# Four edits to a fused attention and mixture-of-experts kernel: memory of the front, mixing of the heads by batch, output projection in three passes, gates multiplied on GpSimd

## Chip, cores, metric

One core of one Trainium2 chip. The metric is device time in microseconds (us) of one execution; lower is better. Engines are called PE (TensorE), ACT (ScalarE), DVE (VectorE), POOL (GpSimd) and SP (SyncE, here a DMA queue).

## The reference

`x` is 4 sequences of 512 tokens with 512 features, in float32. With `xn` its layer norm, the result is `x + attention(xn) + experts(xn)`.

```python
x = conv1d(xn, conv_w, 3 taps) + conv_b          # 512 -> 3*128
q, k, v = split(x)                               # blocks of 128 tokens
qh, kh, vh = q@wq + bq, k@wk + bk, v@wv + bv     # 16 heads of 64
p = softmax(causal(qh * scale @ kh.T))           # inside each 128-token block
o = (p @ vh) @ wo + bo                           # mix the heads: 1024 -> 128
attention = o @ proj_w + proj_b                  # widen: 128 -> 512
experts = sum over the top 2 of 8 experts of gate * (silu(xn@w1) * (xn@w3)) @ w2   # 800 hidden
```

## The kernel before

The kernel has three stages, each a block of programs for the five engines, which meet at the end of a block.

**Front.** It normalises 16 tiles of 128 rows in five groups (`norm`, DVE), transposes them (`transpose_x`, PE), splits each transposed tile into a high and a low part in the fp32r format (`hi_x` on ACT, `lo_x` on DVE) and runs the convolution as 12 units (4 batches by q, k, v). A unit is 12 products, each as three fp32r matmuls (`three_passes`: high by high, high by low, low by high), written in 3 parts of 4 products; `p` numbers the 36 parts. The convolution's weights `cw` are split in the same way by `hi_cw` and `lo_cw`, one for each of q, k, v. Between parts PE does the router's matmuls and transposes at places written out by hand. The order of ACT's and DVE's work is written out by hand too, and each engine takes its list strictly in order. DVE computes the routing; POOL scatters the rows to their experts with 32 indirect DMAs; SP stores the convolved units 3 to 11 (`store_qkv`) through a buffer `staged`, loads the first expert's raw weights (`first_raw`), and writes eight rows of zeros.

**Experts.** 39 tiles of 128 rows, each with an up and a down projection in three passes. SP loads the weights, POOL splits them.

**Back.** 32 steps `g` (4 batches, 2 halves of 8 heads, 4 token blocks). In step `g` PE does `values(g)`, sometimes `mix` or `widen`, `scores(g+3)`, `transpose_p(g+1)` and three projections (`project`, numbered `p`, 96 in all, 20 of them ahead of step 0 and none after step 25). DVE masks and takes the row maxima (`mask_scores`, `max_scores`, for `g+3`), copies half of the transposed probabilities (`pT_copy`), inverts the row sums (`inverse(g+2)`), copies K and V projections (`kv_copy`) and adds the result (`finish`). ACT does eight exponentials a step (`exps(g+2)` in two halves), `oT_copy`, its half of `pT_copy`, Q copies, and `weigh`. POOL scales the probabilities (`scale(g+2)`, after `inverse(g+2)`), gathers expert rows (`gather`) and adds them (`add`): one (tile, k) unit a step, 32 in all.

`mix(n)` is 8 plain fp32 matmuls of 128 columns for one of 16 token tiles, `widen(n)` one plain fp32 matmul of 512 columns a step later. Both use bank 2, which the projections use too. For the first three batches a `mix` stands in steps 5, 7, 9, 11, 13, ... 27 and a `widen` in the step behind it.

## Time and profile before

| what | value |
|---|---|
| median of 3 runs | 973.74 us (973.11 to 974.23) |
| the profiled execution's own time | 973.49 us |
| its span, first to last instruction | 971.5 us |
| PE matmul busy | 908.1 us, 93% |
| DVE, ACT, POOL busy | 380.2, 317.0, 406.1 us |
| mean granted TensorE clock | 0.984 |

"Busy" is the share of the span in which an instruction of the engine was running; matmuls overlap one another, so their mean duration is longer than the distance between two starts. In the timeline a row gives the start, the time, the engine, the line, what it writes and reads and how many instructions are merged; a bracket says how long the engine was idle before it and what ended that.

### The profile page before, as it was taken

The page shows a single profiled execution, that of the slowest core. Times are in us where ns is not written, and L with a number is a line of the kernel's source. Part 1 is how long each engine was busy: PE and PEld are TensorE (multiplying, and loading weights), DVE is VectorE, ACT ScalarE, POOL GpSimd, SP SyncE. Part 2 cuts the span into 40 slices and gives each one's busy share as a digit, 9 for nine tenths or more (in the row PEclk, how much of TensorE's full clock was granted, in tenths as well). Part 3 has the DMA queues.
Part 4 walks back from the last instruction along what each step waited for, and adds up shares of the span by engine and source line. Part 5 has one row for each costly group of instructions (what it writes and reads, how often), then busy time and mean ns, then how long its engine had stood idle before and what let it go on. Part 6 is the DMA issues. An engine that isn't in the chain of part 4 may idle for free. (4 is left out here: it accounts for less than half of the span.)

```text
span 971.5 us, 17302 instructions
## 1 busy us (share of the span) xinstructions
PE 908.1 (93%) x5448; PEld 798.6 (82%) x5449; DVE 380.2 (39%) x753; ACT 317.0 (33%) x905; POOL 406.1 (42%) x258
## 2 busy tenths in 40 slices
PE   4899985999999999999999999999987999999986
PEld 3688865999999999999999999999966877777765
DVE  7556205222222222222322222222226766666662
ACT  2221005111211211211121121121115987778774
POOL 1002732906706607639049092400001666556564
PEclk9999996999999999999999999999999999999999
DMA  7002982523513513525225252511100142422222
GB/s 293 1 1 100 413 323 93 171 108 103 170 43 113 166 37 119 164 66 162 88 67 173 75 167 94 192 65 35 32 22 23 34 131 77 138 70 85 69 69 95
DMA packets 37349, 108.01 MB, mean 111 GB/s; under 512 B 4544, under 2 KB 5568, under 8 KB 37312
## 3 DMA queue, kind: packets, MB, share of 16 engines
q1 hardware_dynamic: 19760, 65.57, 19.6%
q0 software_dynamic: 6320, 21.50, 6.8%
q10 hardware_dynamic: 11232, 20.45, 6.5%
q8 instruction: 23, 0.38, 0.2%
q14 instruction: 14, 0.11, 0.0%
HBM read 77.62 MB, written 29.88 MB: 111 GB/s over the span
## 5 line engine op out<-in xcount | busy, mean ns | idle before, releaser
L64 PE MATMUL bank<-whi,xTh 128*128 x624 | 218.5, 350 | 4.4 <-DVE xTl L934 4.4
L66 PE MATMUL bank<-whi,xTl 128*128 x624 | 215.6, 346 | 0.0
L65 PE MATMUL bank<-wlo,xTh 128*128 x624 | 214.4, 344 | 0.0
L875 ACT ACTIVATE silu<-bank 128x384 f32<-128x384 f32 x78 | 39.4, 505 | 442.1 <-PE bank L66 442.1
L687 POOL CAST whi<-shared 128x1536 fp32r<-128x1536 f32 (+2 forms) x49 | 67.5, 1377 | 229.2 <-PE bank L818 196.6
L694 POOL TENSOR_TENSOR wlo<-shared,whi 128x1536 fp32r<-128x1536 f32 (+1 forms) x42 | 150.9, 3592 | 3.4
L64 PEld LDWEIGHTS bank<-whi,xTh 128*128 128x128 f32 x624 | 118.4, 190 | 6.8 <-issue 5.0
L65 PEld LDWEIGHTS bank<-wlo,xTh 128*128 128x128 f32 x624 | 118.3, 190 | 2.6
L66 PEld LDWEIGHTS bank<-whi,xTl 128*128 128x128 f32 x624 | 117.9, 189 | 0.4
L929 DVE TENSOR_TENSOR act<-silu,bank 128x384 f32<-128x384 f32 x78 | 42.9, 550 | 163.1 <-PE bank L805 163.1
L1236 ACT ACTIVATE s<-s,nmax 128x128 f32<-128x128 f32 x256 | 99.2, 391 | 12.0 <-DVE nmax L1315 11.8
L1078 POOL TENSOR_TENSOR s<-s,rinv 128x1024 f32<-128x1024 f32 x32 | 60.7, 1898 | 92.2 <-DVE rinv L1319 92.1
L64 PE MATMUL bank<-whi,aTh 128*128 x234 | 96.0, 410 | 3.1 <-DVE aTh L944 3.1
L66 PE MATMUL bank<-whi,aTl 128*128 x234 | 92.9, 397 | 0.0
L65 PE MATMUL bank<-wlo,aTh 128*128 x234 | 92.9, 397 | 0.0
L1063 POOL DMA_INDIRECT ye<-expert_rows,y_slot x32 | 31.9, 996 | 105.7 <-DMA expert_rows<-ysb 101.0
L952 DVE TENSOR_TENSOR ysb<-bank,pjb 128x512 f32<-128x512 f32 x39 | 27.0, 692 | 122.9 <-PE bank L818 122.9
L296 POOL DMA_INDIRECT dispatched_rows<-xb,slot x32 | 31.6, 987 | 96.2 <-DVE padrowi L602 86.8
L64 PE MATMUL bank<-xT,cw 128*128 128x512 f32 x144 | 59.0, 410 | 7.8 <-DVE cw L510 7.8
L1308 DVE TENSOR_TENSOR s<-bank,mask 128x512 f32<-128x512 f32 x64 | 41.2, 686 | 53.6 <-PE bank L1137 53.6
L65 PE MATMUL bank<-xT,cw 128*128 128x512 f32 x144 | 57.9, 402 | 0.0
L66 PE MATMUL bank<-xT,cw 128*128 128x512 f32 x144 | 57.8, 401 | 0.0
(188 smaller groups left out, 1444.8 us busy)
## 6 DMA issues: line engine op xcount, KB each, us to landing
shared<-in_experts SPq DMA_DIRECT2D x28, 768.0 KB, 4.4
shared<-in_experts SPq DMA_DIRECT2D x14, 832.0 KB, 4.5
xrow<-dispatched_rows ACTq DMA_DIRECT2D x39, 256.0 KB, 2.6
expert_rows<-ysb ACTq DMA_DIRECT2D x39, 256.0 KB, 2.0
qkv_parts<-staged SPq DMA_DIRECT2D x9, 512.0 KB, 5.7
qkv<-qkv_parts POOLq DMA_DIRECT2D x3, 1536.0 KB, 7.7
res<-in_x SPq DMA_DIRECT2D x16, 256.0 KB
out<-res SPq DMA_DIRECT2D x16, 256.0 KB, 2.0
```

The source lines that it names most:

```text
L64: nc.tensor.matmul(out, hi, rhi, start=first, stop=False)
L65: nc.tensor.matmul(out, hi, rlo, start=False, stop=False)
L66: return nc.tensor.matmul(out, lo, rhi, start=False, stop=last)
L296: g.indirect_dma_start(xg_d[:, :], bass.IndirectOffsetOnAxis(ap=slot[:, k, i:i + 1].bitcast(U32), axis=0), xb[:, i, :], None).then_inc(sen ...
L687: return eng.activation(dst, src, ACT.Copy) if eng is nc.scalar else eng.tensor_copy(dst, src)
L694: return eng.tensor_tensor((wlo if i < NPC - 1 else whi)[rows, at], source(i, half, rows), whi[rows, at].bitcast(F32), ALU.subtract)
L875: s.activation(silu[:, f0:f0 + f], (hA1, hB1)[part][:, 0:f], ACT.Silu).then_inc((siluA, siluB)[part], 1)
L929: v.tensor_tensor(act[:, f0:f0 + f], silu[:, f0:f0 + f], (hA3, hB3)[part][:, 0:f], ALU.mult)\
L1063: g.indirect_dma_start(ye[:, n % 2, k, :], None, y_d[:, :], bass.IndirectOffsetOnAxis(ap=y_slot[:, k, n:n + 1].bitcast(U32), axis=0))\
L1078: g.tensor_tensor(s[:, st % RINGS], s[:, st % RINGS], rinv[:, st % 2, :].unsqueeze(2).to_broadcast([P, GH, P]), ALU.mult).then_inc(p_scale ...
L1236: last = sc.activation(s[:, st % RINGS, j, :], s[:, st % RINGS, j, :], ACT.Exp, bias=nmax[:, st % RINGS, j:j + 1], accum_out=rsum[:, st % ...
L1308: last = v.tensor_tensor(s[:, st % RINGS, par * GP:(par + 1) * GP, :], banks[S_BANKS[par]][:].rearrange("p (j k) -> p j k", j=GP), mask[:] ...
```

## The change

- **Memory of the front.** `staged` shrinks from six units to two, taken in turn by the unit number; a third user of one half has to wait until the store before it has landed. `xT1` leaves the region into which `first_raw` is loaded, so that SP issues those loads as soon as `cw` is split. `cw` becomes three tensors. The waits for the stores move from POOL to ACT, ahead of its fifth split in the experts' block.
- **Orders in the front.** `hi_cw(0)`/`lo_cw(0)` stand behind two tiles rather than four; `hi_cw(2)`/`lo_cw(2)` stand ahead of tiles 6 and 7 and of `norm(3)`; `norm(4)` stands behind tiles 10 and 11; PE's router matmuls and transposes move by about one part, `ranks` by one.
- **Start of the back.** `transpose_p(0)` stands ahead of `scores(2)`; DVE and ACT take their copies, maxima and exponentials in another order.
- **Mix.** One batch at once, 8 matmuls of 512 columns, in steps 9, 17 and 25, into the bank of `values`; ACT and DVE split the result into a high and a low part. The last batch is mixed in two halves of 256 columns, spread over the last steps.
- **Widen.** Three fp32r passes rather than one plain fp32 matmul, in steps 10 to 13, 18 to 21, 26 to 29, and four in the tail. `values` of the next step waits until `finish` has read the bank.
- **Gates.** `weigh` on ACT is gone; POOL multiplies the gathered rows by the gate inside `add`. Units start in step 4, one a step, and two a step from step 28.

```diff
-S_BANKS, PT_BANKS, PV_BANK, FILL_BANKS, OUT_BANK = (0, 1), (4, 5), 6, (3, 7, 2), 2
+S_BANKS, PT_BANKS, PV_BANK, FILL_BANKS = (0, 1), (4, 5), 6, (3, 7, 2)
...
+        middle = Placed(nc, base + 4 * PIECE_AT[FIRST], quarter[2])
+        xT2, xT0 = middle("xT2", [P, 2, DC, LP], F32R), middle("xT0", [P, 2, DC, LP], F32R)
+        staged = middle("staged", [P, 2, 2, LEN], F32R)
+        rest = Placed(nc, quarter[2], quarter[3] - UNIT)
+        xT1 = rest("xT1", [P, 2, DC, LP], F32R)
...
+        late = Placed(nc, quarter[3] - UNIT, end)
+        cw2, cw0, cw1 = (late(f"cw{n}", [P, 2, NJ, W], F32R) for n in (2, 0, 1))
+        cw = (cw0, cw1, cw2)
+        xb = late("xb", [P, NT, DM])
...
-            return t["qkv0"] if b == 0 else staged[:, b % 2]
+        def converted(u):
+            return t["qkv0"][:, u] if u < PROJ else staged[:, u % 2]
...
                 sp.wait_ge(conv_hi, u + 1)
                 sp.wait_ge(conv_lo, u + 1)
-                sp.dma_start(qkv_d[b, n], staged[:, b % 2, n].bitcast(F32)).then_inc(t["qkv_stored"][b], 16)
-
-            for u in range(PROJ, 2 * PROJ):
-                store_qkv(u)
+                sp.dma_start(qkv_d[u // PROJ, u % PROJ], staged[:, u % 2].bitcast(F32)).then_inc(t["qkv_stored"][u % 2], 16)
+
             sp.wait_ge(cw_lo, PROJ)
             for i in range(FIRST):
                 at = slice(PIECE_AT[i], PIECE_AT[i + 1])
                 sp.dma_start(t["first_raw"][:, at], experts[0, :, at]).then_inc(t["first_loaded"], 16)
+            for u in range(PROJ, 4):
+                store_qkv(u)
 
             sp.wait_ge(routed, 1)
             for e in range(NE):
                 r = sp.value_load(padrowi[0:1, e:e + 1], min_val=0, max_val=DUMP - P)
                 sp.dma_start(xg_d[bass.ds(r, P), :], zrow[:]).then_inc(zero_sent, 16)
-            for u in range(2 * PROJ, UNITS):
+            for u in range(4, UNITS):
...
             for p in range(UNITS * PARTS):
                 if p == 3:
-                    router(0)
-                if p == 4:
                     transpose_x(4)
                     transpose_x(5)
-                if p == 5:
+                if p == 4:
+                    router(0)
                     transpose_x(6)
                     transpose_x(7)
+                if p == 6:
                     transpose_logits(0)
                 if p == 7:
...
+                if p == 10:
                     transpose_logits(1)
-                if p == 10:
-                    router(2)
                     transpose_x(12)
                     transpose_x(13)
                 if p == 11:
+                    router(2)
                     transpose_x(14)
                     transpose_x(15)
-                    transpose_logits(2)
                 if p == 12:
                     router(3)
+                    transpose_logits(2)
                 if p == 13:
                     transpose_logits(3)
-                if p == 17:
+                if p == 16:
                     ranks()
...
+                if u >= PROJ + 2:
+                    a.wait_ge(t["qkv_stored"][u % 2], 16 * ((u - PROJ) // 2))
...
             deviations(1)
-            for i in range(TPB):
-                hi_x(i)
+            hi_x(0)
+            hi_x(1)
             hi_cw(0)
+            hi_x(2)
+            hi_x(3)
             a.wait_ge(gate_loaded, 16)
             a.wait_ge(zeroed, 1)
             s.activation(g128[:, :, 0:NE], gTf[:], ACT.Copy).then_inc(g_hi, 1)
@@ -439,24 +445,26 @@
             hi_cw(1)
             a.wait_ge(columns_loaded, 16)
             hi_conv(0)
-            copy_lT(0)
             hi_x(4)
             hi_x(5)
-            deviations(3)
+            hi_cw(2)
             hi_x(6)
             hi_x(7)
-            hi_cw(2)
+            copy_lT(0)
+            deviations(3)
             hi_conv(1)
-            copy_lT(1)
             hi_x(8)
             hi_x(9)
-            deviations(4)
+            copy_lT(1)
             hi_x(10)
...
             norm(1)
-            for i in range(TPB):
-                lo_x(i)
+            lo_x(0)
+            lo_x(1)
             lo_cw(0)
+            lo_x(2)
+            lo_x(3)
             d.wait_ge(g_hi, 1)
             v.tensor_tensor(g128[:, :, NE:2 * NE], gTf[:], g128[:, :, 0:NE].bitcast(F32), ALU.subtract).then_inc(g_lo, 1)
             norm(2)
             lo_cw(1)
-            lo_conv(0)
             lo_x(4)
             lo_x(5)
-            norm(3)
+            lo_conv(0)
+            lo_cw(2)
             lo_x(6)
             lo_x(7)
-            lo_cw(2)
+            norm(3)
             lo_conv(1)
             lo_x(8)
             lo_x(9)
-            norm(4)
             lo_x(10)
             lo_x(11)
+            norm(4)
...
+                if i == 4:
+                    a.wait_ge(t["qkv_stored"][0], 16 * 4)
+                    a.wait_ge(t["qkv_stored"][1], 16 * 5)
...
-        def wo_step(n):
-            return 8 * (n // TPB) + 5 + 2 * (n % TPB) if n < 3 * TPB else STEPS - 3 + n % TPB
-
-        def at_step(g):
-            wo = [n for n in range(NT) if wo_step(n) == g]
-            outs = [n for n in range(NT) if wo_step(n) + 1 == g]
-            return (wo or [None])[0], (outs or [None])[0]
+
+        LAST = BATCH - 1
+        HALF = LEN // 2
+
+        def mixed_at(g):
+            return (g - 9) // 8 if g >= 9 and (g - 9) % 8 == 0 and (g - 9) // 8 < LAST else None
+
+        def widened_at(g):
+            b, k = (g - 10) // 8, (g - 10) % 8
+            return b * TPB + k if g >= 10 and k < TPB and b < LAST else None
+
+
+        def added_at(g):
+            units = range(max(g - 4, 0), g - 3) if g < 28 else range(2 * g - 32, 2 * g - 30)
+            return [(u // TOPK, u % TOPK) for u in units]
...
             def add(n, k):
+                pool.wait_ge(gathered[n % 2][k], 16 * (n // 2 + 1))
+                g.tensor_scalar(ye[:, n % 2, k, :], ye[:, n % 2, k, :], gates[:, k, n:n + 1], None, ALU.mult).then_inc(weighed, 1)
                 pool.wait_ge(weighed, 2 * n + k + 1)
...
                 if st + 2 < STEPS:
                     scale(st + 2)
-                if n + 1 < NT:
-                    gather(n + 1, k)
-                add(n, k)
+                for n, k in added_at(st):
+                    if n + 1 < NT:
+                        gather(n + 1, k)
+                    add(n, k)
...
+                if mixed_at(st - 1) is not None:
+                    pe.wait_ge(att_hi, mixed_at(st - 1) + 1)
+                    pe.wait_ge(att_lo, mixed_at(st - 1) + 1)
+                if widened_at(st - 1) is not None:
+                    pe.wait_ge(out_ready, widened_at(st - 1) + 1)
...
-            def mix(n):
-                b, k = n // TPB, n % TPB
-                pe.wait_ge(oT_ready, 8 * b + TPB + k + 1)
-                if n <= 3 * TPB:
-                    last_triple(wo_step(n) - 1)
-                if 1 <= n <= 3 * TPB:
-                    pe.wait_ge(out_ready, n)
-                for c in range(HP):
-                    last = nc.tensor.matmul(banks[OUT_BANK][:, 0:P], wo_s[:, c, :], oT[b % 2][:, c, k * P:(k + 1) * P],
+            def mix(part, chunks, cols):
+                b = min(part, LAST)
+                for c in chunks:
+                    last = nc.tensor.matmul(banks[mix_bank(part)][:, cols], wo_s[:, c, :], oT[b % 2][:, c, cols],
                                             start=c == 0, stop=c == HP - 1)
-                last.then_inc(wo_done, 1)
+                return last
...
-                nc.tensor.matmul(banks[out_bank(n)][:], att[:, n % 2, :], pj_s[:], start=True, stop=True).then_inc(out_done, 1)
+                pe.wait_ge(att_hi, min(n // TPB, LAST) + 1 + n // (LAST * TPB + 2))
+                pe.wait_ge(att_lo, min(n // TPB, LAST) + 1 + n // (LAST * TPB + 2))
+                tok = slice(n % TPB * P, (n % TPB + 1) * P)
+                three_passes(nc, banks[out_bank(n)][:], att[:, 0, tok], att[:, 1, tok], pj[:, 0, :], pj[:, 1, :])\
+                    .then_inc(out_done, 1)
...
-            for p in range(2 * GP + 2, TRIPLES + 2):
-                project(p)
-            scores(2)
-            for p in range(TRIPLES + 2, AHEAD - 3):
+            for p in range(2 * GP + 2, AHEAD - 4):
                 project(p)
             transpose_p(0)
-            for p in range(AHEAD - 3, AHEAD):
+            scores(2)
+            for p in range(AHEAD - 4, AHEAD):
                 project(p)
             for g in range(STEPS):
-                wo, outs = at_step(g)
                 values(g)
-                if outs is not None:
-                    widen(outs)
-                if wo is not None:
-                    mix(wo)
+                if g == STEPS - 1:
+                    widen(LAST * TPB)
+                    pe.wait_ge(masked, STEPS)
+                    widen(LAST * TPB + 1)
                 if g + 3 < STEPS:
                     scores(g + 3)
                 if g + 1 < STEPS:
                     transpose_p(g + 1)
+                if mixed_at(g) is not None:
+                    pe.wait_ge(oT_ready, g + 1)
+                    mix(mixed_at(g), range(HP), slice(0, LEN)).then_inc(wo_done, 1)
+                if widened_at(g) is not None:
+                    if widened_at(g) == 0:
+                        pe.wait_ge(pj_hi, 1)
+                        pe.wait_ge(pj_lo, 1)
+                    pe.wait_ge(oT_ready, g + 1)
+                    widen(widened_at(g))
                 for place in range(3):
                     if triple_at(g, place) is not None:
                         project(triple_at(g, place))
+                if g == STEPS - 3:
+                    pe.wait_ge(v_ready, HALVES * TPB)
+                    mix(LAST, range(GP), mix_columns(LAST))
+                    mix(LAST + 1, range(GP), mix_columns(LAST + 1))
+                if g == STEPS - 2:
+                    pe.wait_ge(oT_ready, STEPS - 2)
+                    mix(LAST, range(GP, HP), mix_columns(LAST)).then_inc(wo_done, 1)
+            pe.wait_ge(oT_ready, STEPS)
+            mix(LAST + 1, range(GP, HP), mix_columns(LAST + 1)).then_inc(wo_done, 1)
             widen(NT - 2)
-            mix(NT - 1)
             widen(NT - 1)
...
+            def mixed_hi(part):
+                a.wait_ge(wo_done, part + 1)
+                cols = mix_columns(part)
+                sc.activation(att[:, 0, cols], banks[mix_bank(part)][:, cols], ACT.Identity, bias=t["bos"]).then_inc(att_hi, 1)
...
                 q_copy(p)
             exps(0, 0)
             exps(0, 1)
             q_copy(TRIPLES)
+            q_copy(TRIPLES + 2)
             exps(1, 0)
-            for p in range(TRIPLES + 1, AHEAD - 1):
-                q_copy(p)
+            pT_copy(0)
             exps(1, 1)
-            pT_copy(0)
+            q_copy(TRIPLES + 4)
+            q_copy(TRIPLES + 6)
             for g in range(STEPS):
-                wo = at_step(g)[0]
                 q_copy(triple_at(g - 1, 2))
                 if g + 2 < STEPS:
                     exps(g + 2, 0)
                 oT_copy(g)
                 if g + 2 < STEPS:
                     exps(g + 2, 1)
-                if wo is not None:
-                    mixed(wo)
                 if g + 1 < STEPS:
                     pT_copy(g + 1)
-                weigh(g // 2, g % 2)
+                if g == 5:
+                    sc.activation(pj[:, 0, :], pj_s[:], ACT.Copy).then_inc(pj_hi, 1)
+                if mixed_at(g) is not None:
+                    mixed_hi(mixed_at(g))
+                if g == STEPS - 2:
+                    mixed_hi(LAST)
                 q_copy(triple_at(g, 0))
                 q_copy(triple_at(g, 1))
-            mixed(NT - 1)
+            mixed_hi(LAST + 1)
...
+                v.scalar_tensor_tensor(att[:, 1, cols], banks[mix_bank(part)][:, cols], t["bos"],
+                                       att[:, 0, cols].bitcast(F32), ALU.add, ALU.subtract).then_inc(att_lo, 1)
...
             kv_copy(2 * GP + 1)
             mask_scores(1)
+            kv_copy(2 * GP + 2)
+            inverse(0)
+            kv_copy(2 * GP + 3)
             max_scores(1)
-            for p in range(2 * GP + 2, TRIPLES + 2):
-                kv_copy(p)
-            inverse(0)
+            kv_copy(TRIPLES + 1)
+            kv_copy(TRIPLES + 3)
+            pT_copy(0)
             mask_scores(2)
-            for p in range(TRIPLES + 2, AHEAD - 3):
-                kv_copy(p)
+            inverse(1)
+            kv_copy(TRIPLES + 5)
             max_scores(2)
-            pT_copy(0)
-            inverse(1)
-            kv_copy(AHEAD - 3)
             for g in range(STEPS):
-                outs = at_step(g)[1]
                 kv_copy(triple_at(g - 1, 1))
                 kv_copy(triple_at(g - 1, 2))
-                if outs is not None:
-                    finish(outs)
                 if g + 3 < STEPS:
                     mask_scores(g + 3)
                 if g + 1 < STEPS:
                     pT_copy(g + 1)
                 if g + 2 < STEPS:
                     inverse(g + 2)
+                if widened_at(g) is not None:
+                    finish(widened_at(g))
                 if g + 3 < STEPS:
                     max_scores(g + 3)
+                if g == 5:
+                    d.wait_ge(pj_hi, 1)
+                    v.tensor_tensor(pj[:, 1, :], pj_s[:], pj[:, 0, :].bitcast(F32), ALU.subtract).then_inc(pj_lo, 1)
+                if mixed_at(g) is not None:
+                    mixed_lo(mixed_at(g))
+                if g == STEPS - 2:
+                    mixed_lo(LAST)
                 kv_copy(triple_at(g, 0))
+            for n in range(LAST * TPB, LAST * TPB + 2):
+                finish(n)
+            mixed_lo(LAST + 1)
             finish(NT - 2)
```

## Rows read from the trace of the kernel before

**Rows 1.** The page's first part: busy time and share of an engine, instructions.
```profile
PE 908.1 (93%) x5448; PEld 798.6 (82%) x5449; DVE 380.2 (39%) x753; ACT 317.0 (33%) x905; POOL 406.1 (42%) x258
```
**Rows 2.** Waits of PE: waiting line, releaser: us in total, times, longest.
```profile
PE bank L783 <- DMA xrow<-dispatched_rows: 10.6, 1, 10.6
```
**Rows 3.** Timeline, start of the front, DVE.
```profile
12.54 1.28 DVE L505 TENSOR_TENSOR xT<-bank,xT 128x512 fp32r<-128x512 f32 x2
...
16.23 1.76 DVE L510 TENSOR_TENSOR cw<-cwf,cw 128x1536 fp32r<-128x1536 f32 x1 [0.68 <-ACT cw L414]
```
**Rows 4.** Timeline, PE around the third unit of the convolution.
```profile
37.96 0.39 PE L65 MATMUL bank<-xT,cw 128*128 128x512 f32 x1
...
40.26 0.40 PE L66 MATMUL bank<-xT,cw 128*128 128x512 f32 x1
44.53 0.50 PE L64 MATMUL bank<-xT,cw 128*128 128x512 f32 x1 [3.87 <-DVE cw L510]
...
48.74 0.39 PE L66 MATMUL bank<-xT,cw 128*128 128x512 f32 x1
```
**Rows 5.** Timeline, DVE: first and last operation of `norm(4)`.
```profile
53.33 2.46 DVE L484 BATCH_NORM_STATS2 stats<-xb 128x6 f32<-128x512 f32 x4
...
57.90 1.92 DVE L498 TENSOR_SCALAR xb<-xb,mv,rstd 128x512 f32<-128x512 f32 x4
```
**Rows 6.** Timeline of SP's DMA issues: the eight zero rows.
```profile
98.07 11.61 SPq L263 DMA_DIRECT2D dispatched_rows<-zrow  x8
```
**Rows 7.** Timeline, PE, start of the back; L1157 is `values`, here g=0 and 1.
```profile
740.44 0.50 PE L64 MATMUL bank<-qkv,pw 128*128 128x512 f32 x1 [1.93 <-DVE vh L1299]
...
741.33 1.88 PE L1137 MATMUL bank<-qk 64*128 64x128 f32 x16
...
751.47 1.69 PE L1157 MATMUL bank<-pT,vh 128*64 128x128 f32 x16 [2.18 <-ACT pT L1243]
...
758.26 1.09 PE L1157 MATMUL bank<-pT,vh 128*64 128x128 f32 x16
```
**Rows 8.** Timeline, PE, `values` of g=3, 4, 11, 12; `widen` (L1184) and `scores` of g=10.
```profile
768.70 1.09 PE L1157 MATMUL bank<-pT,vh 128*64 128x128 f32 x16
...
773.91 1.09 PE L1157 MATMUL bank<-pT,vh 128*64 128x128 f32 x16
...
818.04 1.10 PE L1184 MATMUL bank<-pj_s,att 128*128 128x512 f32 x2 [0.41 <-DVE qk L1303]
819.07 1.16 PE L1137 MATMUL bank<-qk 64*128 64x128 f32 x16
...
823.27 1.09 PE L1157 MATMUL bank<-pT,vh 128*64 128x128 f32 x16
...
830.46 1.09 PE L1157 MATMUL bank<-pT,vh 128*64 128x128 f32 x16
```
**Rows 9.** PE's `widen` matmuls: duration min/median/max, first and last start.
```profile
L1184 PE MATMUL bank<-pj_s,att x32: 592/630/697, 789.2 to 967.7; 128*128 128x512 f32 x32
```
**Rows 10.** Groups by line and shape: count, busy us, mean ns, idle before.
```profile
L1236 ACT ACTIVATE s<-s,nmax 128x128 f32<-128x128 f32 x256 | 99.2, 391 | 12.0 <-DVE nmax L1315 11.8
...
L1078 POOL TENSOR_TENSOR s<-s,rinv 128x1024 f32<-128x1024 f32 x32 | 60.7, 1898 | 92.2 <-DVE rinv L1319 92.1
...
L1074 POOL TENSOR_TENSOR res<-res,ye 128x512 f32<-128x512 f32 x32 | 41.1, 1286 | 6.3 <-ACT ye L1254 5.8
...
L1315 DVE TENSOR_REDUCE nmax<-s 128x8 f32<-128x1024 f32 x32 | 37.5, 1171 | 0.1
...
L1063 POOL DMA_INDIRECT ye<-expert_rows,y_slot x32 | 31.9, 996 | 105.7 <-DMA expert_rows<-ysb 101.0 <-issue 0.6
...
L687 POOL CAST whi<-shared 96x512 fp32r<-96x512 f32 x7 | 4.3, 612 | 0.0
```
**Rows 11.** Timeline of the tail: `values` of g=26; the last `finish`.
```profile
930.88 1.09 PE L1157 MATMUL bank<-pT,vh 128*64 128x128 f32 x16 [0.31 <-DVE pT L1323]
...
968.30 0.69 DVE L1328 TENSOR_TENSOR res<-bank,res 128x512 f32<-128x512 f32 x1 [2.67 <-PE bank L1184]
```

90 lines of the change are left out of this document (35 added, 55 removed).

## The prediction

> **What bounds the kernel now.** I read the page first: PE is busy 93% of the span, the next engine 42% [rows 1]. A share of 93% does not say that every microsecond is needed, so I went on to PE's waits: the longest single one, 10.6 us, is at the start of the experts' block, for rows that come back from memory [rows 2]. Nothing in the change touches it, nor the experts' loop, where PE has no wait. So only the front and the back can change, and I read both in the timeline, PE against the engine that it waits for.
>
> **Front, three terms.** (1) The first product waits for `lo_cw(0)`, which ends at 16.23+1.76 = 17.99 [rows 3]. In the new order it follows two `lo_x`, and two more come behind it: 12.54 + 1.28 + 1.76 + 1.28 = 16.86 [rows 3]. That is **-1.1**. (2) Before the third unit PE stands idle for 3.87 us, released by `lo_cw(2)`, which sat behind `norm(3)` and two tiles [rows 4]. Now it is ahead of them: carried forward it ends near 32, and PE reaches that unit near 39: **-3.9**. (3) After that pause PE ran slowly: from 37.96 to 40.26 ten passes took 2.30 us, 0.23 each, while the eleven from 44.53 to 48.74 took 4.21 us where 11 x 0.23 = 2.53 would do [rows 4]. Those are the two levels of the clock, and the lower one came after the engine had stood idle: **-1.6**. Against this, `norm(4)` now stands behind tiles 10 and 11. From its first operation to its first normalised row it needs 4.57 + a quarter of 1.92, 5.1 us [rows 5]. Carrying the DVE's list forward, it starts near 50.7, the row is there at 55.8, and PE asks for it at part 10, near 55: **+0.8** (0 to 1.3). Front: **-5.8**, bounds -4.2 (the clock falls all the same) to -6.6.
>
> What I cost at nothing there: unit 6 may not overwrite its half of `staged` until unit 4 is stored, and SP issues that store behind the eight zero rows, 11.6 us [rows 6]. Routing ends near 82, so the store lands near 98, and ACT's copy of unit 6 slips from 93 to 98. Behind it only the later copies queue; PE needs that bank again for unit 9, near 110. If that cover of 12 us were gone, each microsecond of store would be one on the path. The earlier `first_raw` loads and earlier routing help nobody: PE still ends the front. ACT's new wait in the experts' block is for stores that landed during the 10.6 us of rows 2.
>
> **Start of the back.** PE lost 1.93 us before projection 13 (a DVE copy that stood behind `max_scores(1)`), then ran at the lower clock (`scores` 1.88 against 1.16 [rows 7, 8], and as much again in the projections), then waited 2.18 us for ACT's `pT_copy(0)`, and step 0 took 758.26-751.47 = 6.79 [rows 7] against 5.21 for a full one [rows 8]. In the new order the DVE copy is ahead of the maximum, `pT_copy(0)` is ahead of the second four exponentials and `transpose_p(0)` ahead of `scores(2)`. Carried forward, PE waits about 0.8 us for projection 13 and otherwise follows its queue. Saved: 1.1 + 1.4 + 2.2 + 1.6 = **-6.3**. Low end -4.5, if a low clock remains after the 0.8.
>
> **The middle, step 1 to step 26.** It took 930.88-758.26 = 172.6 us [rows 7, 11]. A step without `mix` or `widen` takes 773.91-768.70 = 5.21 [rows 8], with everything that ACT does now. New: 14 such steps, 72.9. A `widen` is three passes, 3 x 0.23 and a little, 0.75; eight of those steps, 8 x 5.96 = 47.7. The `mix` of a batch is eight plain fp32 matmuls of 512 columns, a shape that stands in the trace as `widen`: alone, one takes 819.07-818.04 = 1.03 from start to start [rows 8]; its two instructions last 0.63 each [rows 9], and if a plain one overlaps the next as an fp32r one does (0.40 long, 0.23 apart [rows 4]), they are 0.46 apart, 0.9 a pair. So a batch costs 7.3 (7.1 to 8.2); four old `mix` steps cost 4 x (830.46-823.27-5.21) = 7.9 [rows 8]. Steps 9 and 17: 2 x 12.5 = 25.0. Step 25 has one projection instead of three, so `values(26)` waits for the low part of the mix, about 1.65 after the matmuls (two copies of 512 columns, one behind the other, with gaps): 2.95+7.3+1.65 = 11.9. Sum 157.5: **-15.1** (-12 to -16). The gain is thus not in the columns, which are as many as before, but in the waits that the shared bank 2 brought (0.41 in the step of [rows 8]) and in `widen`, 0.75 for 1.03.
>
> Does another engine become the bound in a step of 5.21? ACT loses `weigh`. DVE's loop exponentials, inverse, (finish), maximum, exponentials is 8 x 0.39 + 1.17 + about 0.9 for the small ones = 5.2, and 5.9 with `finish` in it [rows 10]: level with PE. POOL has scale 1.90, gather 1.00 and add 1.29 [rows 10], with gaps about 4.4; the gate multiply comes on top. The trace has none on POOL. Below it lies a copy of 512 columns, 0.61; above it the add of two tensors, 1.29 [rows 10]. It reads one tensor and a column, so it is nearer the copy: I take **0.75**. That makes 5.25, and since `scale` ends about 1.1 us ahead of the transposes that need it, nothing is lost.
>
> The Trainium skill, "GPSIMD Engine Reference", section 4.1, calls one-input work on this engine roughly line-rate and two-input work about twice VectorE's time; its section 8 adds that GpSimd shares its SBUF interfaces with VectorE, with contention when VectorE reads two SBUF inputs. The first agrees with the copy and the add in rows 10; the second speaks against the move, and no row before isolates it. If it held here the price would move to that of the second rival below.
>
> **The tail.** From `values(26)` to the end it is 971.5-930.88 = 40.6 [rows 11]. PE alone would get faster. But POOL now starts its units four steps late and does two a step from step 28. A unit is 1.00+0.75+1.29 and gaps, 3.2 us; without a gather 2.1. `scale(30)` can start 5.0 into step 28, which begins 10.8 after `values(26)` (5.1 and 5.7: exponentials, inverse, finish, maximum in a ring). From there POOL is never idle: scale 1.9, two units 6.4, scale 1.9, four units 12.8, the last two 4.2, together 27.2. Then `finish` 0.8 and the 971.5-968.99 = 2.5 that follow it [rows 11]. End: 10.8+5.0+27.2+0.8+2.5 = 46.3, **+5.7**. In the same frame PE and DVE alone would end 7 us sooner.
>
> **Sum.** -5.8-6.3-15.1+5.7 = -21.5 on the span, 971.5 to 950.0. Outside the span the profiled execution had 973.49-971.5 = 2.0; it stood 0.25 below the median. I say **952 us**.
>
> **Rivals.** *The clock and the lump cost more.* Low clock stays at both pauses (+1.6, +1.8) or a lone matmul's 1.03 holds for the mix (+0.9 x 3.5 = 3.3): about 956. For it: 0.8 us pauses remain in both places. Against: they are less than half of the two that the low clock followed (3.87 and 1.93).
> *The multiply costs as much as the add*, 1.29. POOL needs 5.8 in steps of 5.21: 11 such steps lose 0.6 each less the slack of 1.1 in each of three runs, +3.3; in the tail eight units lose 0.54, +4.4. About 960.
> *POOL bounds everything, slower than before.* Same places: middle 11 x (w-0.75) - 3.3 + 8 x (w-1.45), tail 8 x (w-0.75). This passes 21.5 at w near 1.95; at w = 2.5 it is +38, 990. For it only that no row shows the operation; against, every one-tensor row of POOL.
> *The tail's POOL queue is hidden anyway*, or units run at the bare copy's price: -1.3 to -7, 943 to 951.
> *The change doesn't do what it says in the front*: a late store or load restores the stall, +5.5, 957.5.
>
> **Chances.** Forecast (948 to 955) 0.46; clock and lump 0.2; dear multiply 0.14; hidden tail 0.1; front stall back 0.05; slower 0.03, with 0.02 for no net gain. Range 944 to 961 leaves out under 2 in 10. A difference under 0.2%, 2 us, can't be told from none. Faster 0.95, same 0.01, slower 0.04.
>
> **What would show it.** Right: no wait of PE in the third unit, none before `values(0)`; steps of 5.2 and 6.0; mix lumps near 7.3; POOL's multiply near 0.75; in the tail `finish` waiting for POOL's add, and POOL without a gap. Wrong: a POOL multiply above 1, PE's clock low again near 40 or 741, `values` waiting for `finish`, transposes waiting for `scale`.

## The result, and the profile after

The kernel after takes **963.0 us** (median of four runs, 962.46 to 963.44), the kernel before 973.99 beside it (four runs, 973.11 to 975.67). The ratio is 0.9885, 95% interval 0.9868 to 0.9902. The forecast was 952.0, range 944 to 961: faster, as said, but by about half of what was said, and outside the range by 2.0. The profiled execution of the kernel after has a span of 960.7 us against 971.5.

The first view is the page's first part, to be held against [rows 1]:

```profile
PE 900.0 (94%) x5288; PEld 786.9 (82%) x5289; DVE 384.9 (40%) x759; ACT 293.5 (31%) x863; POOL 456.4 (48%) x290
```

PE lost only 8 us of busy time and POOL gained 50. The page's chain that ended last says where that matters; its shares are of the span:

```profile
POOL 16%; issue 5%; PE 3%; ACT 1%; DVE 1%; POOLq 0%; DVEq 0%
POOL ye L1096 5%; POOL res L1103 4%; POOL s L1107 3%; POOL ye L1090 3%; ACT s L1267 1%; PE bank L64 1%; PE bank L1160 1%; PE bank L65 1%; PE bank L66 1%; PE bank L1167 0%; PE bank L1185 0%; POOL qkv L1112 0%; POOLq L993 0%; DVE s L1339 0%; DVE nmax L1346 0%
```

L1096 is the multiply by the gate, and it leads. The answer for that line (duration in ns, min/median/max, first and last start) gives the price that the prediction had to bound, for a tile whose add is 1.29 and whose copy (on 96 partitions) is 0.61 in [rows 10]:

```profile
L1096 POOL TENSOR_SCALAR ye<-ye,gates x32: 1562/1584/1594, 767.6 to 954.5; 128x512 f32<-128x512 f32 x32
```

**1.58 us**, not 0.75. The timeline of POOL in one plain step of the middle shows a queue with gaps of no more than 0.16 us, 6.0 us from one `scale` to the next:

```profile
777.04 1.89 POOL L1107 TENSOR_TENSOR s<-s,rinv 128x1024 f32<-128x1024 f32 x1
779.09 1.02 POOL L1090 DMA_INDIRECT ye<-expert_rows,y_slot  x1 [0.16 <-issue]
780.15 1.59 POOL L1096 TENSOR_SCALAR ye<-ye,gates 128x512 f32<-128x512 f32 x1
781.82 1.28 POOL L1103 TENSOR_TENSOR res<-res,ye 128x512 f32<-128x512 f32 x1
783.06 1.90 POOL L1107 TENSOR_TENSOR s<-s,rinv 128x1024 f32<-128x1024 f32 x1
```

PE follows it. Its timeline of the same stretch has `values` (L1185) 6.0 apart, and the transposes waiting for the scaled probabilities; the batch's mix behind them takes 7.03:

```profile
782.10 1.09 PE L1185 MATMUL bank<-pT,vh 128*64 128x128 f32 x16
...
785.01 1.09 PE L1167 MATMUL bank<-ident,s 128*128 128x128 f32 x8 [0.72 <-POOL s L1107]
...
788.10 1.09 PE L1185 MATMUL bank<-pT,vh 128*64 128x128 f32 x16
...
791.94 7.03 PE L1192 MATMUL bank<-oT,wo_s 128*128 128x512 f32 x16
```

The waits of PE from 740 us to the end (us in total, times, longest):

```profile
PE bank L1167 <- POOL s L1107: 8.8, 11, 2.2
PE bank L1185 <- DVE res L1365: 3.7, 3, 1.4
PE bank L64 <- DVE att L1359: 1.3, 2, 1.2
PE bank L1185 <- ACT att L1286: 0.9, 1, 0.9
```

Eleven waits for POOL's `scale`, nine of them (5.5 us) in the middle and two (3.3 us) in the tail. Before, PE had none of them and POOL waited for the DVE instead, 92 us in all [rows 10]; now that is 43.1. In the tail it is plainer. The timeline of its last 10 us, against [rows 11], where the last `finish` waited for PE:

```profile
951.76 0.69 DVE L1365 TENSOR_TENSOR res<-bank,res 128x512 f32<-128x512 f32 x1 [6.57 <-POOL res L1103]
952.48 6.10 SPq L1076 DMA_DIRECT2D out<-res  x2
953.28 1.26 POOL L1103 TENSOR_TENSOR res<-res,ye 128x512 f32<-128x512 f32 x1
954.52 1.56 POOL L1096 TENSOR_SCALAR ye<-ye,gates 128x512 f32<-128x512 f32 x1
956.17 1.26 POOL L1103 TENSOR_TENSOR res<-res,ye 128x512 f32<-128x512 f32 x1
957.53 0.69 DVE L1365 TENSOR_TENSOR res<-bank,res 128x512 f32<-128x512 f32 x1 [5.08 <-POOL res L1103]
```

PE's last work ends at 947; the rest is GpSimd multiplying and adding, the last `finish` and its store. PE's clock fell in this tail, where before it was 1.00 in each stretch of 5 us from 925 to 965: granted 0.66 in 925 to 930 and in 935 to 940 us, with eight transposes in 1.83 us in place of 1.09, behind waits of 1.37, 1.37 and 1.05 us, and again behind one of 2.24. PE is not what ends last here.

The front and the start of the back went as forecast. PE in 25 to 50 us, by windows (busy us and instructions of PE, PEld, DVE, ACT, POOL; granted clock; DMA share; GB/s), the stretch of [rows 4]; then its timeline at part 10, and at the start of the back against [rows 7]:

```profile
25.00:50.00 25.00, 25.00 (x128) 20.52 (x127) 13.63 (x30) 8.11 (x14) 0.00 (x0) 1.00 0.49 195
```
```profile
55.45 1.11 PE L316 MATMUL bank<-ident,xb 128*128 128x128 f32 x8 [0.72 <-DVE xb L506]
```
```profile
731.35 0.50 PE L64 MATMUL bank<-qkv,pw 128*128 128x512 f32 x1 [0.68 <-DVE vh L1330]
...
734.84 1.16 PE L1160 MATMUL bank<-qk 64*128 64x128 f32 x16
...
739.14 1.09 PE L1185 MATMUL bank<-pT,vh 128*64 128x128 f32 x16
...
744.37 0.88 PE L1185 MATMUL bank<-pT,vh 128*64 128x128 f32 x12
```

No pause and the full clock in the third unit; 0.68 us before projection 13, where 0.8 was foreseen, scores at 1.16 in place of 1.88 behind it, and `values(0)` behind no wait.

Cut at the same four places, the two executions compare so (us; "experts" is cut at PE's first transpose of gathered rows, 151.81 before and 144.00 after; `values(1)` and `values(26)` as in the prediction, the latter at 906.74):

| stretch | before | after | difference | predicted |
|---|---|---|---|---|
| to the first transpose: front | | | -6.0 | -5.8 |
| to the first transpose: handover | | | -1.8 | 0 |
| first transpose to `values(1)` | 606.5 | 600.4 | -6.1 | -6.3 |
| `values(1)` to `values(26)` | 172.6 | 162.4 | -10.2 | -15.1 |
| `values(26)` to the end | 40.6 | 54.0 | +13.3 | +5.7 |
| span | 971.5 | 960.7 | -10.8 | -21.5 |

The front's part of the first two is the shift of ACT's last convolution copy, 141.24 to 135.25. Middle and tail fell short by 4.9 and 7.6, and both hold POOL's queue. Three questions were left: is it the price of the multiply or its place in POOL's queue; what in the instruction is dear; and what made the handover 1.8 us shorter.

### The profile page after: what moved, and what is told of

The parts are those of the page before. It is cut to its first block and busy times, and to the rows that moved or that the text cites. A ratio compares the mean times of both kernels' runs of the same rounds, so it can differ in the third digit from the quotient of the medians.

```text
span 960.7 us, 16956 instructions
## 1 busy us (share of the span) xinstructions
PE 900.0 (94%) x5288; PEld 786.9 (82%) x5289; DVE 384.9 (40%) x759; ACT 293.5 (31%) x863; POOL 456.4 (48%) x290
## 5 line engine op out<-in xcount | busy, mean ns | idle before, releaser
L1107 POOL TENSOR_TENSOR s<-s,rinv 128x1024 f32<-128x1024 f32 x32 | 61.1, 1910 | 43.2 <-DVE rinv L1350 43.1
L64 PEld LDWEIGHTS bank<-whi,aTh 128*128 128x128 f32 x234 | 44.4, 190 | 12.2 <-issue 3.3
```

Of the source, the lines that this page charges most:

```text
L64: nc.tensor.matmul(out, hi, rhi, start=first, stop=False)
L1107: g.tensor_tensor(s[:, st % RINGS], s[:, st % RINGS], rinv[:, st % 2, :].unsqueeze(2).to_broadcast([P, GH, P]), ALU.mult).then_inc(p_scale ...
```

## The experiments

In what follows "middle" is `values(1)` to `values(26)` and "tail" the rest of the span, from each kernel's profiled execution. Ratios are to the kernel before beside the same runs (973.41 us for the first four, 975.45 for the next four, 974.41 for the last four), with 95% intervals. One execution is profiled for each kernel. The tails leave out what lies ahead of them, and that varies: the ten kernels with the whole change, run 12 included, reach `values(1)` between 743.7 and 745.5 us.

**1. The multiply back on ScalarE, all else of the change kept.**

```diff
 # POOL, add(n, k)
-                pool.wait_ge(gathered[n % 2][k], 16 * (n // 2 + 1))
-                g.tensor_scalar(ye[:, n % 2, k, :], ye[:, n % 2, k, :], gates[:, k, n:n + 1], None, ALU.mult).then_inc(weighed, 1)
 # ACT
+            def weigh(n, k):
+                a.wait_ge(gathered[n % 2][k], 16 * (n // 2 + 1))
+                sc.activation(ye[:, n % 2, k, :], ye[:, n % 2, k, :], ACT.Copy, scale=gates[:, k, n:n + 1]).then_inc(weighed, 1)
 # ACT, in the loop behind pT_copy(g + 1)
+                for n, k in added_at(g):
+                    if 2 * n + k >= 0:
+                        weigh(n, k)
```

> The changed kernel with one thing undone: all 32 gate multiplies run on ACT again (a unit's two in the step in which POOL adds it), POOL keeps the late units. Theory 1, the price: the multiply takes 1.58 us on POOL, so POOL needs 6.0 us in steps of 5.21. Then the stretch from values(1) to values(26) falls from 162.4 to about 157.5 and the tail from values(26), 54.0, to 10.8+5.0+21.1+0.8+2.5 = 40.2: 963.0 - 4.9 - 13.8 = 944. Theory 2, the place: the units are late and doubled, whatever the multiply costs; then the tail stays above 50 and the time above 958.

Measured: 946.8 us (946.22 to 947.31), ratio 0.9723 (0.9707 to 0.9740). Middle 156.9, tail 43.9. The price it is: without the multiply in POOL's queue PE's waits in the back are these, the scaled probabilities down from 8.8 to 0.3.

```profile
PE bank L64 <- DVE att L1364: 4.4, 2, 3.3
PE bank L1183 <- DVE res L1370: 3.7, 3, 1.4
PE bank L1183 <- ACT att L1288: 0.9, 1, 0.9
...
PE bank L1165 <- POOL s L1105: 0.3, 1, 0.3
```

It is 2.8 us above the figure expected. The first row is where to look: PE waits 3.3 us for the last batch's mixed columns, the clock granted in the 5 us from 935 is 0.62, and the last mix takes 3.35 us, where it takes 1.99 in run 7. Runs 7 to 10 take it up. ScalarE does the same 32 products at half GpSimd's price, from the groups by line and shape:

```profile
L1283 ACT ACTIVATE ye<-ye,gates 128x512 f32<-128x512 f32 x32 | 22.9, 719 | 7.4 <-DMA ye<-expert_rows,y_slot 7.4
```

**2. Only the last eight units on ScalarE** (those of steps 28 to 31), with a semaphore of their own.

```diff
 # POOL
+                if 2 * n + k < 24:
+                    pool.wait_ge(gathered[n % 2][k], 16 * (n // 2 + 1))
+                    g.tensor_scalar(ye[:, n % 2, k, :], ye[:, n % 2, k, :], gates[:, k, n:n + 1], None, ALU.mult).then_inc(weighed, 1)
...
 # ACT
...
+                for n, k in added_at(g):
+                    if 2 * n + k >= 24:
+                        weigh(n, k)
```

> The changed kernel with only the last eight multiplies (units 24 to 31, the doubled steps) on ACT. Theory 1: the middle stays at 162.4 with PE waiting for the scaled probabilities, the tail falls by 13.8 to about 40: 949. Theory 2: above 958.

Measured: 952.57 us (952.11 to 952.99), ratio 0.9782 (0.9766 to 0.9799). Middle 162.4, as in the kernel after; tail 43.7, as in run 1, where 40 was expected (949 in all): here too the longest wait for `att` is long, 3.8 us. The two losses are separate and add up: 10.3 us in the tail here and 5.5 in the middle of run 1 are 15.8, and run 1, which has both, is 15.6 shorter in these two stretches.

**3. The front alone,** on the kernel before: `front()` and its memory as in the kernel after, with the two waits for its stores ahead of tile 4 of the experts' block.

```diff
-        t["qkv_stored"] = [sem(f"qkv_stored{b}") for b in range(BATCH)]
+        t["qkv_stored"] = [sem(f"qkv_stored{i}") for i in range(2)]
...
+                    a.wait_ge(t["qkv_stored"][0], 16 * 4)
+                    a.wait_ge(t["qkv_stored"][1], 16 * 5)
```

> The kernel before with only the front's new memory and order (and the wait for the stores moved to ACT). Theory A: the front saves 6.0 by its end and the handover to the experts another 1.8, as in the changed kernel, because ACT's row load was not held up behind a loaded DMA queue: 973.9 - 7.8 = 966. Theory B: the handover's 1.8 is chance of one execution: 968 on the median.

Measured: 964.26 us (963.09 to 965.35), ratio 0.9900 (0.9883 to 0.9916). The span is 963.6, 7.9 less: 5.9 to the end of the convolution, 1.6 at the handover and 0.3 in the experts' block; the middle and the tail are those of before, so nothing is given back. The median is 9.2 below the kernel before beside it and 1.7 below the 966 expected; the profiled execution is the longest of the four.

**4. The start of the back alone,** on the kernel before: its order ahead of step 0 on PE, ACT and DVE.

```diff
 # PE
-            for p in range(2 * GP + 2, TRIPLES + 2):
-                project(p)
-            scores(2)
-            for p in range(TRIPLES + 2, AHEAD - 3):
+            for p in range(2 * GP + 2, AHEAD - 4):
                 project(p)
             transpose_p(0)
-            for p in range(AHEAD - 3, AHEAD):
+            scores(2)
+            for p in range(AHEAD - 4, AHEAD):
                 project(p)
 # ACT
             exps(1, 0)
-            for p in range(TRIPLES + 1, AHEAD - 1):
-                q_copy(p)
-            exps(1, 1)
             pT_copy(0)
+            exps(1, 1)
...
```

> The kernel before with only the new order of the back's start. Values(1) comes 6.1 us earlier, the rest is as before: 973.9 - 6.1 = 967.8. If the gain needed the later steps' changes too (ACT without the gate multiply), it is under 4: 970 or more.

Measured: 968.5 us (967.66 to 969.02), ratio 0.9949 (0.9932 to 0.9966). `values(1)` comes 5.9 us earlier, 6.1 counted from the first transpose as in the table; middle and tail are those of before within 0.2.

**5 and 6. What in the multiply is dear.** Both are the kernel after with one instruction rewritten; run 5 replaces the gate by a constant.

```diff
-                g.tensor_scalar(ye[:, n % 2, k, :], ye[:, n % 2, k, :], gates[:, k, n:n + 1], None, ALU.mult).then_inc(weighed, 1)
+                g.tensor_scalar(ye[:, n % 2, k, :], ye[:, n % 2, k, :], 0.5, None, ALU.mult).then_inc(weighed, 1)
```

> The kernel after with one change: GpSimd's multiply of each gathered row takes the constant 0.5 in place of the gate's column, same instruction, same tile, same place; the output is no longer the reference's, and nothing else changes. Theory 'the column is dear': what makes the multiply 1.58 us, above the copy's 0.61 and the add's 1.28, is the per-partition scalar that it reads. Then the constant form takes 0.6 to 0.8 us, the middle falls from 162.4 to about 157, the tail from 54.0 to about 47, and the time is near 951. Theory 'the operation is dear': the scalar form of this instruction costs 1.58 us on GpSimd whatever its second operand. Then the row stays at 1.58 and the time at 963.

```diff
-                g.tensor_scalar(ye[:, n % 2, k, :], ye[:, n % 2, k, :], gates[:, k, n:n + 1], None, ALU.mult).then_inc(weighed, 1)
+                g.tensor_tensor(ye[:, n % 2, k, :], ye[:, n % 2, k, :], gates[:, k, n:n + 1].to_broadcast([P, DM]), ALU.mult).then_inc(weighed, 1)
```

> The kernel after with the same multiply written as a two-input operation: the gathered row times the gate's column stretched over the row (a stride of zero), the form in which GpSimd already scales the probabilities at 1.90 us per 128x1024. Theory 'it is the scalar form': the two-input multiply of 128x512 takes between half of that, 0.95, and the add's 1.28 us. At 1.28 the middle would be about 160 and the tail about 51, near 958; at 0.95 near 954. Theory 'a multiply with a gate is dear in any form' leaves 1.58 and 963.

Measured: 961.3 us (960.13 to 962.1), ratio 0.9857 (0.9841 to 0.9873), with the constant; 951.2 us (950.72 to 952.24), ratio 0.9749 (0.9733 to 0.9765), with the column stretched over the row. The two groups:

```profile
L1096 POOL TENSOR_SCALAR ye<-ye 128x512 f32<-128x512 f32 x32 | 48.5, 1517 | 0.9
```
```profile
L1096 POOL TENSOR_TENSOR ye<-ye,gates 128x512 f32<-128x512 f32 x32 | 33.6, 1051 | 0.5
```

So the column is not what costs: a constant still takes 1.52. The scalar form of the multiply is dear on this engine, and the two-input form with a stretched column, which reads more, is a third cheaper. With it, the transposes' waits for `scale` fall to 1.1 us in two waits, the middle to 156.6, the tail to 48.6. The time is below the 954 to 958 that went with prices of 0.95 to 1.28: that expectation was too cautious, since in the middle 1.05 is as good as no multiply at all (156.9 in run 1).

**7. Two reorderings on top of run 1.** In run 1, ScalarE's copy of the last batch's mixed columns stood behind weighings that waited for their rows, and the DVE's `finish` of steps 26 to 28 behind a reciprocal that waited for ScalarE.

```diff
 # ACT
                 for n, k in added_at(g):
-                    if 2 * n + k >= 0:
+                    if g < STEPS - 2:
                         weigh(n, k)
...
                 if g == STEPS - 2:
                     mixed_hi(LAST)
+                for n, k in added_at(g):
+                    if g >= STEPS - 2:
+                        weigh(n, k)
 # DVE
+                if widened_at(g) is not None and g >= 26:
+                    finish(widened_at(g))
                 if g + 2 < STEPS:
                     inverse(g + 2)
-                if widened_at(g) is not None:
+                if widened_at(g) is not None and g < 26:
                     finish(widened_at(g))
```

> The kernel in which ScalarE does the weighing, with two things reordered at the end. ScalarE copies the last batch's mixed columns (step 30) ahead of the weighing of that step's two rows, and VectorE finishes the output tiles of steps 26 to 28 ahead of that step's reciprocal. Theory 'queued behind': TensorE's 3.3 us wait for VectorE's att at 929.8 to 933.1 of that run is the ScalarE copy standing behind two weighings that wait for their gathered rows, and the 0.9, 1.4 and 1.4 us waits of steps 26 to 28 are the finish standing behind a reciprocal that waits for ScalarE. Both go, the last mix starts some 3 us earlier, and the time is 941 to 944 in place of 946.8. Rival 'GpSimd's adds come last': the last rows are summed at 938.3 there, little before their finish at 941.3, so at most 3 us come back, and if the row gathers set the end it stays above 945.5.

Measured: 944.61 us (944.53 to 944.92), ratio 0.9683 (0.9667 to 0.9699), tail 42.5. The time is 0.6 us above what was expected of the theory. Against run 1 the tail is 1.4 shorter, the medians are 2.2 apart and the ratios 3.9; the kernels before beside the two differ by 2.0, so the tail is the safer figure. The waits moved:

```profile
PE bank L64 <- DVE att L1367: 3.9, 2, 3.7
PE bank L1183 <- ACT pT L1272: 3.0, 3, 1.3
...
PE bank L1183 <- DVE res L1373: 0.9, 1, 0.9
```

The `finish` waits fell from 3.7 to 0.9, but behind them stand waits for `pT` from ScalarE, 3.0; run 10 shows what sets these. And the wait for `att` is as long as ever, now at the very last mix, whose copy still stood behind two weighings.

**8. The last four units on the DVE,** multiply and add in one instruction.

```diff
+            def add_weighed(n, k):
+                d.wait_ge(gathered[n % 2][k], 16 * (n // 2 + 1))
...
+                r = res[:, n % TPB, :]
+                v.scalar_tensor_tensor(r, ye[:, n % 2, k, :], gates[:, k, n:n + 1], r, ALU.mult, ALU.add).then_inc(summed, 1)
...
```

> As the run with the two things reordered, and for the last two output tiles VectorE, idle in the tail, multiplies and adds each gathered row in one operation, so that GpSimd and ScalarE do nothing for these four rows but gather them. Theory 'GpSimd's adds come last in the tail': 1 to 2 us below the run without it. Rival 'TensorE's chain of last mix and last three-pass products comes last': the same time within 0.2%, whoever adds.

Measured: 942.78 us (942.47 to 943.45), ratio 0.9665 (0.9649 to 0.9681), tail 39.0. The fused instruction takes 0.75 us where ScalarE and GpSimd take 0.72 and 1.29 one after the other. But this run frees both engines at once, so the next one parts them.

**9. Run 7 with the last two weighings behind the copy,** adds left on GpSimd.

```diff
 # ACT, after the loop
             mixed_hi(LAST + 1)
+            weigh(NT - 1, 0)
+            weigh(NT - 1, 1)
 # ACT, in the loop
-                    if g >= STEPS - 2:
+                    if g == STEPS - 2:
                         weigh(n, k)
```

> The run with the two things reordered left ScalarE's copy of the very last mixed columns behind the weighing of the last two gathered rows: TensorE waits 3.7 us for att there, and the run with VectorE's fused adds, where ScalarE weighs none of these rows, was 1.8 us faster. That can be the freed ScalarE or the freed GpSimd. Here ScalarE still weighs and GpSimd still adds all rows, but the last two weighings stand behind the copy. Theory 'the copy stood in the queue': the wait for att falls to about 1.2 us and the time to 942.8 within 1 us. Rival 'GpSimd's adds': with the last weighing later, the last add ends later, and the time is 944.6 or above.

Measured: 943.99 us (942.47 to 944.33), ratio 0.9682 (0.9666 to 0.9698). By the time alone this is undecided: it lies between 942.8 and 944.6, and the interval of its ratio overlaps those of both. The profile of it shows both theories at work, one after the other: the longest wait for `att` fell from 3.7 to 1.2 and the tail from 42.5 to 40.5, and then the last `finish` waits for GpSimd:

```profile
937.87 1.26 POOL L1101 TENSOR_TENSOR res<-res,ye 128x512 f32<-128x512 f32 x1 [0.35 <-ACT ye L1283]
939.24 0.69 DVE L1375 TENSOR_TENSOR res<-bank,res 128x512 f32<-128x512 f32 x1 [1.36 <-POOL res L1101]
```

In the tails, one execution each, the copy's place is worth 2.0 (42.5 to 40.5) and the adds another 1.5 (to 39.0).

**10. The cheap form on GpSimd for the first twelve tiles,** ScalarE only for tiles 12 and 13, the DVE for the last two.

```diff
+                if n < 12:
+                    pool.wait_ge(gathered[n % 2][k], 16 * (n // 2 + 1))
+                    g.tensor_tensor(ye[:, n % 2, k, :], ye[:, n % 2, k, :],
+                                    gates[:, k, n:n + 1].to_broadcast([P, DM]), ALU.mult).then_inc(weighed, 1)
...
```

> The best version so far, but the rows of the first twelve tiles are weighed on GpSimd in the two-input broadcast form (1.05 us) in place of ScalarE's 0.66. ScalarE's chain in the three-pass steps 26 to 28 is eight exponentials of 0.6 us, two copies of 0.6 and a weighing: 6.6 us, above the 5.9 us of the step, and TensorE waits 3.0 us there for ScalarE's pT. Theory 'ScalarE is the bound of these steps': these waits shrink to under 1 us and the time is 939.5 to 941.5. Rival 'GpSimd at 5.4 us a step takes its place': GpSimd's scaled probabilities come later, TensorE waits on them instead, and the time is 942 to 945.

Measured: 942.3 us (941.73 to 943.03), ratio 0.9672 (0.9656 to 0.9688), the same as run 8 within the measurement. The time is the rival's: `pT` 2.4 in two waits in place of 3.0 in three, and 1.1 for GpSimd's probabilities in place of 0.7 in run 8.

```profile
PE bank L1189 <- ACT pT L1278: 2.4, 2, 1.3
...
PE bank L1171 <- POOL s L1110: 1.1, 1, 1.1
```

The sum that made ScalarE the bound of these steps was wrong. Its exponentials start 0.39 us apart, not 0.6, and in run 8 its list of step 27, weighing included, lasts from 908.27 to 913.04, 4.8 us and not 6.6. Then it waits for the DVE's maximum. The same place in run 8 and in run 10, where ScalarE has no weighing there:

```profile
913.38 0.40 ACT L1266 ACTIVATE s<-s,nmax 128x128 f32<-128x128 f32 x1 [0.34 <-DVE nmax L1355]
```
```profile
911.46 0.40 ACT L1271 ACTIVATE s<-s,nmax 128x128 f32<-128x128 f32 x1 [0.96 <-DVE nmax L1360]
```

The 0.6 us taken from ScalarE became a longer wait. The rows fit a ring of PE's scores, the DVE's mask, `finish` and maximum, and ScalarE's exponentials and copy.

Runs 8 and 10 are the fastest of the study: some 20 us below the kernel after and 32 below the kernel before.

**11 and 12. The handover.** ScalarE's issue of the first row load took 4.0 us before and 0.4 after. The edit is waits alone, once to the kernel before and once to the kernel after, seven in each; one execution of each. In this loop the kernel before has three waits for stores and the kernel after has seven.

```diff
                 a.wait_ge(conv_done, u + 1)
+                if u >= PROJ + 2:
+                    a.wait_ge(conv_done, u + 1)
```

> The kernel before with seven more wait instructions on ScalarE in the front, each for a semaphore that it has waited for already: no work is changed. It asks what made ScalarE's issue of the first row load take 4.0 us there and 0.4 us in the kernel after, where seven waits for stores were added to the same loop. Theory 'place in the instruction stream': the issue falls to 0.4 us, or moves to another value. Rival 'what the queues carry at that moment': it stays at 4.0 us.

> The kernel after with seven such waits more. Theory 'place in the instruction stream': the 0.4 us issue of the first row load can turn into another value, up to 4.0 us. Rival 'what the queues carry': it stays at 0.4 us.

The timelines of ScalarE at this place: the kernel before, the same with the waits, and the kernel after.

```profile
141.24 0.69 ACT L427 ACTIVATE staged<-bank,columns_s 128x512 fp32r<-128x512 f32 x1 [7.64 <-PE bank L66]
145.37 4.01 ACTq L858 DMA_DIRECT2D xrow<-dispatched_rows  x1
```
```profile
141.38 0.69 ACT L429 ACTIVATE staged<-bank,columns_s 128x512 fp32r<-128x512 f32 x1 [7.64 <-PE bank L66]
145.18 0.40 ACTq L860 DMA_DIRECT2D xrow<-dispatched_rows  x1
```
```profile
135.25 0.69 ACT L431 ACTIVATE staged<-bank,columns_s 128x512 fp32r<-128x512 f32 x1 [7.67 <-PE bank L66]
139.06 0.40 ACTq L866 DMA_DIRECT2D xrow<-dispatched_rows  x1
```

Seven idle waits on the kernel before make the issue 0.40 us, and PE's first transpose moves from 151.81 to 150.09, the 1.7 us of the handover. No transfer and no work was changed for it, so the rival that asks what the queues carry finds no support. It is one execution, but the value goes with the kernel throughout: 4.0 in the kernel before and in run 4, which share this loop, and 0.40 in run 11 and in all eleven kernels with the new front. The kernel after keeps its 0.40 with seven waits more (963.77 us); so this run doesn't show that the other value can come back. Whether it is the place of the instruction in the stream, or the moment at which ScalarE comes to it, these runs don't part. The kernel before with the waits took 970.73 us in its one execution; 1.2 us of its shorter span lie between the first transpose and `values(0)` and have no explanation here.

## Why the prediction was wrong

**The step that failed** is the term of the gate's multiply: "It reads one tensor and a column, so it is nearer the copy: I take 0.75", with 1.29, the add, as its upper bound. It measured 1.58, above the bound. The prediction's own rule for this price w (third rival) gives +6.9 in the middle and +6.6 in the tail at w = 1.58: 965.5, and 963.7 with the handover's 1.8, where 963.0 was measured. That it comes so near is in part luck: it puts the middle at 164.4 and the tail at 52.9, and they were 162.4 and 54.0. At w = 1.05, the price in run 6, it loses nothing in the middle and gives 157.5, with a tail of 48.7; run 6 has 156.6 and 48.6, and 951.2 us. The mechanism of the second rival was the right one, at a price that the rival did not reach; only the third went past it, for 1.95 and 2.5; the forecast "nothing is lost" in the middle was right as a condition, since it holds at 1.05. Three slips in the prediction's arithmetic touch neither forecast nor range: 4.4 + 0.75 is 5.15 and not 5.25, the rule passes 21.5 at w near 1.88 and not 1.95, and a hidden tail of -7 is 945 and not 943.

**Why the bound was no bound.** It ranked instructions of GpSimd by how many tensors they read. Runs 5 and 6 refute that order: one tensor and a constant 1.52, one tensor and a stretched column 1.05, two tensors 1.28. Why the scalar form is dear inside the engine no run shows. The range should have gone past the add, since no row of [rows 10] was the scalar form. The Trainium skill, "GPSIMD Engine Reference", section 4.1, calls one-input work on this engine roughly line-rate; the trace disagrees for this form, 1.58 us where the copy of 512 columns takes 0.61 [rows 10] and ScalarE needs 0.72 for the same product, and the measurement decides. Its section 8, on contention with VectorE, was weighed as the thing that speaks against the move. It isn't what the price comes from: before the last `finish` of the kernel after the DVE stood idle for 5.08 us, and the multiply that lies in that gap took 1.56 all the same; and run 6, with the same work on the DVE, has 1.05.

**Front**, -5.8 predicted, -6.0 measured, 5.9 in run 3. These are single executions: over the eleven kernels with this front ACT's last convolution copy starts between 134.98 and 136.50, which is 4.7 to 6.3 earlier than before. Its parts are visible: stall gone, clock 1.00, a pause of 0.72 for `norm(4)` where 0.8 was foreseen. The clock rival falls here, and at the start of the back too: pauses of 0.7 us were followed by full speed, as against those of 3.87 and 1.93 in [rows 4, 7].

**Handover**, 0 predicted, -1.8 measured: an effect outside the argument, found again in all eleven kernels with this front (1.6 to 2.1) and with the seven waits of run 11 (1.9), each from ACT's last convolution copy to PE's first transpose.

**Start of the back**, -6.3 predicted, -6.1 measured, and -6.1 alone in run 4, both from the first transpose.

**Middle**, -15.1 predicted. Without a dear multiply it is -15.7 (run 1) and -16.1 (run 6) against before, so steps, mixes and three passes were rightly sized: the mix 7.03 for 7.3. In the kernel after 5.5 to 5.8 us of it are lost to POOL's queue, as PE's nine waits there say (5.5).

**Tail**, +5.7 predicted, +13.3 measured. The frame was right: POOL's queue starts near the foreseen place (`scale(30)` at 923.05, foreseen 922.5), is never idle for more than 0.16 us and ends the kernel. What it is filled with was 0.83 dearer eight times, 6.6 of the 7.6 us missed. The statement that PE and DVE alone would end 7 us sooner, at 39.3, is borne out by run 8, where PE and the DVE end the kernel: 39.0. Run 1 stays at 43.9, with a queue of ScalarE's own in the way.

**What was costed at nothing.** From unit 5 on each unit waits for the store of the one two before it (the list of the change says "a third user" of a half; it is the second). The late store of unit 4, for which unit 6 waits, came true and was hidden: ScalarE waited 11.29 us for it, to 97.14, where 98 was foreseen.

## What to carry to other kernels

When work moves to an engine, price the exact instruction form there, or let the range run past the dearest row of that engine at this size: a count of inputs does not rank its instructions. Ask next where that engine's queue has no slack: here GpSimd needed 6.0 us in a step of 5.2 and was alone in the tail, and an instruction cheaper by 0.53 us (run 6) gave about 12 us. And at the end of a kernel, look at what each engine has queued ahead of the one copy that the last matmuls wait for; two reorderings and one fused instruction gave 4 us more than run 1. And before an engine is called the bound of a step, read from the timeline whether it waits there: in run 10 the work taken from ScalarE turned into a wait for VectorE.

## What the runs showed of the hardware

GpSimd on a 128x512 fp32 tile: multiply by a per-partition scalar 1.58 us, by a constant 1.52, by a column stretched over the row in the two-input form 1.05, add of two tensors 1.28. The same weighing takes ScalarE 0.72, and VectorE does it with the add in 0.75.

The issue of a DMA from ScalarE can take 4.0 us or 0.4 at the same place of the same work, and in one execution seven waits for semaphores that had already been met went with the change from one to the other.
